# Padded keys for the latent attention, four mixer buffers, earlier query packs and table loads

### What is the reference?

```python
# block 0 mixer: mLSTM, 4 heads of 32
log_d = where(tri, (cs - cs.T)[1:, 1:] + ig.T, neg); m = max(log_d, -1); d = exp(log_d - m)
c = q @ (k.T / sqrt(dh)) * d
n = maximum(sum(c, -1), exp(-m)); h = c / (n + eps) @ v        # then an RMS norm of each head
# block 2 attention: one chosen context row per query, one key-value head, 16 query heads of 8
qp = q @ Wq.T; idx = argmax(qp @ kv.T, -1); mk, mv = split(kv[idx] @ Wkv.T, 2)
out = softmax(qh @ mk.T / sqrt(dh)) @ mv
# block 2 feed-forward: first a latent self-attention, 16 heads of 4
Q, K, V = hs @ q_w + q_b, hs @ k_w + k_b, hs @ v_w + v_b
attn = softmax(Q[..., :4] @ K.T / sqrt(4)); mla_out = (attn @ V) @ o_w + o_b
# ... then 8 experts on mla_out; out = hs + 0.3 * moe_out
# layer norm ahead of each: (x - mean) / sqrt(var + 1e-5)
```

### Which lines change?

In the mixer the decay matrices of the four heads get a buffer each and are weighted in place; the clamp's transposes get another bank and are copied after the last weighting; the weight pieces are converted in another order, the fourth one in the next stage, ahead of its tanh. In the attention on chosen keys both first query packs are made before the wait for the chosen keys, whose placement is a step of its own. For the chosen and the latent attention the table with exp is loaded before the first projections are converted, not after. The latent attention uses padded keys: group 0 is copied by VectorE, groups 1 to 3 are placed by transfers, each after its pack; its filler products are gone, and the last attention's keys are placed when the latent one is done. The roots of the latent stage's layer norm come before the last attention's values are copied.

```diff
 WARM_UP = 8
-WARM_OWN = 2
 PIECE = 1024
...
-def ln_scalar(nc, k, act, i, prep=()):
+def ln_scalar(nc, k, act, i, prep=(), late=()):
     for p in prep:
...
         ln_std(nc, k, act, i)
+    for p in late:
+        p.scalar(act)
     for t in range(T):
...
             self.piece(nc, sp, p)
-        sp.wait_ge(attentions[1].done, 1)
+        attentions[2].place_own(nc, sp)
+        sp.wait_ge(attentions[2].done, 1)
         attentions[3].place_keys(nc, sp)
...
     wide = k.P32[:, 0, :]
-    dT = [k.P32[:, i, 0:W3] for i in range(2)]
-    cT = [k.P32[:, i, 512:512 + W3] for i in range(2)]
+    dT = [k.P32[:, i, at:at + W3] for at in (0, 512) for i in range(2)]
     Vm = k.P32[:, 2, 0:T * NH * (HD + 1)].rearrange("p (t h e) -> p t h e", t=T, h=NH)
...
     lg_bank = lambda r: k.ps[:, 4 + r, :]
-    cols_psum = k.ps[:, 0, 400:400 + 4 * NH]
+    cols_psum = [k.ps[:, b, 400:400 + 2 * NH] for b in (0, 3)]
     out = k.ps[:, 4, 0:T * NH * (HD + 1)].rearrange("p (t h e) -> p t h e", t=T, h=NH)
...
             pe.wait_ge(s_c, r + 1)
-            c = cT[r % 2]
+            c = dT[r]
             nc.tensor.matmul(out[:, 0, r, :], c[:, 0:P], Vm[:, 0, r, :], start=True, stop=True)
...
             for t in range(T):
-                at = NH * (2 * i + t)
-                ins = nc.tensor.transpose(cols_psum[:, at:at + NH], src[:, t * P:(t + 1) * P], k.ident[0:NH, 0:NH])
+                ins = nc.tensor.transpose(cols_psum[i][:, NH * t:NH * (t + 1)], src[:, t * P:(t + 1) * P], k.ident[0:NH, 0:NH])
             ins.then_inc(s_tp, 1)
...
         nc.scalar.activation(em, m_, ACT.Exp, scale=-1.0).then_inc(s_em, 1)
-        L.make_hi(nc, act, 1, scale=False)
         act.wait_ge(s_cols, 1)
...
             act.wait_ge(s_lg, r + 1)
-            if r >= 2:
-                act.wait_ge(s_c, r - 1)
             lg = lg_bank(r)
-            nc.scalar.activation(dT[r % 2][:, 0:N], lg[:, 0:N], ACT.Exp, bias=aT[:, 0, r:r + 1])
-            nc.scalar.activation(dT[r % 2][:, N:W3], lg[:, N:W3], ACT.Exp, bias=aT[:, 1, r:r + 1]).then_inc(s_d, 1)
+            nc.scalar.activation(dT[r][:, 0:N], lg[:, 0:N], ACT.Exp, bias=aT[:, 0, r:r + 1])
+            nc.scalar.activation(dT[r][:, N:W3], lg[:, N:W3], ACT.Exp, bias=aT[:, 1, r:r + 1]).then_inc(s_d, 1)
+        L.make_hi(nc, act, 1, scale=False)
         nc.scalar.preload_act_table_set("sqrt_and_others")
-        L.make_hi(nc, act, 2, scale=False)
         act.wait_ge(s_n, 1)
         nc.scalar.activation(squares, out[:, :, :, 0:HD], ACT.Square).then_inc(s_sq, 1)
-        L.make_hi(nc, act, 3, 0, 2, scale=False)
+        L.make_hi(nc, act, 2, 0, 2, scale=False)
         act.wait_ge(s_ss, 1)
         nc.scalar.activation(ss, ss, ACT.Sqrt).then_inc(s_rs, 1)
-        L.make_hi(nc, act, 3, 1, 2, scale=False)
+        L.make_hi(nc, act, 2, 1, 2, scale=False)
         act.wait_ge(L.s["consts"], 16)
...
         dve.wait_ge(s_tp, 1)
-        nc.vector.tensor_copy(k.small[:, 0:half], cols_psum[:, 0:half]).then_inc(s_cols, 1)
+        nc.vector.tensor_copy(k.small[:, 0:half], cols_psum[0]).then_inc(s_cols, 1)
         L.scale_lo(nc, dve, 0)
-        dve.wait_ge(s_tp, 2)
-        nc.vector.tensor_copy(k.small[:, half:2 * half], cols_psum[:, half:2 * half])
         for r in range(NH):
+            if r == NH - 1:
+                dve.wait_ge(s_tp, 2)
             dve.wait_ge(s_st, r + 1)
             dve.wait_ge(s_d, r + 1)
-            if r >= 2:
-                dve.wait_ge(s_o, r - 1)
-            nc.vector.scalar_tensor_tensor(cT[r % 2], k.ps[:, r, 0:W3], SCALE, dT[r % 2], ALU.mult, ALU.mult).then_inc(s_c, 1)
+            nc.vector.scalar_tensor_tensor(dT[r], k.ps[:, r, 0:W3], SCALE, dT[r], ALU.mult, ALU.mult).then_inc(s_c, 1)
+        st.link(dve, nc.vector.tensor_copy(k.small[:, half:2 * half], cols_psum[1]))
         L.scale_lo(nc, dve, 1)
...
         f.turned_scalar(act)
+        L.make_hi(nc, act, 3, scale=False)
         f.exp_scalar(act)
...
             self.s_v, self.s_vc = [k.sem(f"{tag}_values{x}") for x in ("", "_copied")]
+            self.s_own = k.sem(f"{tag}_first_keys_placed")
+            self.s_places = [None] + [k.sem(f"{tag}_keys_placed{g}") for g in range(1, GROUPS)]
         if self.mqa:
...
-    def rows(self, j):
-        return self.head(j) if self.own else slice(0, P)
-
     def head_keys(self, g, j):
-        return self.K[self.head(j), g, :] if self.own else self.k.KZ[:, 0 if self.mqa else g, j, :]
+        return self.k.KZ[:, 0 if self.mqa else g, j, :]
+    def place_own(self, nc, sp):
+        k = self.k
+        for g in range(1, GROUPS):
+            sp.wait_ge(self.s_prep, self.b_prep + g + 1)
+            for j in range(HG):
+                sp.dma_start(k.KZ[self.head(j), g, j, :], self.K[self.head(j), g, :]).then_inc(self.s_places[g], 16)
...
         for j in js:
+            if self.own and g == 0 and j == 2:
+                pe.wait_ge(self.s_own, 1)
+            if self.own and g and j == 0:
+                pe.wait_ge(self.s_places[g], 16 * HG)
             if 4 * g + j >= 2:
...
             for t in range(T):
-                ins = nc.tensor.matmul(k.ps[:, j % 2, t * N:(t + 1) * N], k.Qs[self.rows(j), g, t * P:(t + 1) * P],
+                ins = nc.tensor.matmul(k.ps[:, j % 2, t * N:(t + 1) * N], k.Qs[:, g, t * P:(t + 1) * P],
                                        self.head_keys(g, j), start=True, stop=True)
...
                 ins = nc.tensor.matmul(k.ps[:, 2 + j, t * N:(t + 1) * N], self.head_keys(g, j)[:, t * P:(t + 1) * P],
-                                       k.Qaug[self.rows(j), g % 2, :], start=True, stop=True)
+                                       k.Qaug[:, g % 2, :], start=True, stop=True)
         ins.then_inc(self.s_st, 1)
...
                 self.max_scores(pe, g + 1, (2, 3))
-            if self.own and g + 1 < GROUPS:
-                if g:
-                    pe.wait_ge(self.s_ex, self.b_ex + 2 * g - 1)
-                warm_up(nc, k, WARM_OWN, 2)
             self.scores_T(pe, 2 * g)
...
         nc, k = self.nc, self.k
+        if self.keys != "ctx":
+            nc.scalar.preload_act_table_set("exp_and_others")
         for g in range(2 if self.keys == "ctx" else 3):
             self.proj_hi(act, g)
-        nc.scalar.preload_act_table_set("exp_and_others")
+        if self.keys == "ctx":
+            nc.scalar.preload_act_table_set("exp_and_others")
         if self.mqa:
...
                                                  k.hi[:, 4 + g % 2, :], ALU.add, ALU.add)
-        if self.mqa and g == 0:
-            for j in range(2, HG):
-                ins = nc.vector.tensor_copy(k.KZ[self.head(j), 0, j, :], self.chosen_keys[self.head(j), :])
+        if self.own and g == 0:
+            k.dve_steps.link(dve, ins)
+            for j in range(HG):
+                ins = nc.vector.tensor_copy(k.KZ[self.head(j), g, j, :], self.K[self.head(j), g, :])
+                if j % 2:
+                    ins.then_inc((self.s_prep, self.s_own)[j // 2], 1)
+            return
+        if self.mqa and g < 2:
+            return
         ins.then_inc(self.s_prep, 1)
+    def place_chosen(self, dve):
+        nc, k = self.nc, self.k
+        dve.wait_ge(self.s_sel, 1)
+        for j in range(2, HG):
+            ins = nc.vector.tensor_copy(k.KZ[self.head(j), 0, j, :], self.chosen_keys[self.head(j), :])
+        ins.then_inc(self.s_prep, 2)
...
         self.pack(dve, 1)
+        if self.mqa:
+            self.place_chosen(dve)
         self.maxima(dve, 0, range(2 if self.own else 0, HG))
...
         ins.then_inc(self.s_oh, 1)
-        dve.wait_ge(self.s_sel, 1)
...
     def scalar(act):
-        ln_scalar(nc, k, act, a.ln, prep)
+        ln_scalar(nc, k, act, a.ln, late=prep)
         a.scalar(act)
...
         nc.scalar.activation(k.attnT[0:rows, :], k.ps[0:rows, 0, 0:N], ACT.Copy).then_inc(lat.s_T, 1)
```

### What does the profiler show before the change?

The page is one execution under the profiler, slowest core; times in us unless marked ns, Lnnn a source line. Parts: engine busy times, 40 slices in busy tenths (PEclk is TensorE's granted clock), DMA queues, the critical chain, the costliest instruction groups (busy, mean ns, idle before and its releaser), DMA issues.

```text
span 251.5 us, 4769 instructions; the slowest of 8 cores (249.0 to 251.5 us)
## 1 busy us (share of the span) xinstructions
PE 225.8 (90%) x1713; PEld 149.4 (59%) x1713; DVE 172.5 (69%) x518; ACT 161.8 (64%) x312; POOL 52.2 (21%) x104
## 2 busy tenths in 40 slices
PE   6899799988899999999889799988999798799973
PEld 2477599973445589999854444552235695354562
DVE  4559966997991878887886971377713535891796
ACT  3679898953678877579736477283376744668630
POOL 7000223550473023547700100001000000010000
PEclk9999999999999999999999999995579999999999
DMA  4999819950034003993000000100000000000000
GB/s 114 248 387 293 280 31 250 319 200 1 0 96 156 3 0 100 268 231 96 0 3 0 0 3 0 27 16 0 3 0 4 0 0 3 0 0 4 0 3 21
DMA packets 6575, 19.87 MB, mean 79 GB/s; under 512 B 1044, under 2 KB 3220, under 8 KB 6040
## 3 DMA queue, kind: packets, MB, share of 16 engines
q1 hardware_dynamic: 6552, 19.57, 26.5%
HBM read 18.91 MB, written 0.13 MB: 76 GB/s over the span
## 4 chain that ended last, share of the span: by engine, by line
PE 55%; DVE 27%; ACT 9%; issue 5%; DMA 2%; SPq 1%; DVEq 0%; ACTq 0%
PE ps L568 12%; DVE small L1388 9%; PE ps L1231 7%; PE ps L825 7%; PE ps L612 6%; PE ps L1217 5%; PE ps L108 4%; PE ps L1190 4%; DVE x L906 3%; DMA consts<-in_consts 2%; ACT w_hi L170 2%; DVE xn L86 2%; PE ps L1160 2%; DVE P L894 2%; PE ps L1241 1%
## 5 line engine op out<-in xcount | busy, mean ns | idle before, releaser
L1388 DVE TENSOR_REDUCE small<-ps 128x2 f32<-128x512 f32 x64 | 41.5, 688 | 5.3 <-PE ps L1190 5.1
L108 PE MATMUL ps<-zeros 128*128 128x512 f16 x148 | 40.3, 402 | 3.0 <-POOL zeros L1793 1.8
L1348 ACT ACTIVATE P<-ps 128x1024 f32<-128x1024 f32 x28 | 28.3, 1024 | 21.2 <-PE ps L1217 21.0
L825 PE MATMUL ps<-w_down,P 128*128 128x128 f32 x244 | 32.6, 278 | 4.3 <-DVE x L906 2.5
L568 PE MATMUL ps<-x_hi,w_hi 128*128 128x256 f16 x129 | 35.2, 273 | 0.5 <-issue 0.4
L906 DVE SCALAR_TENSOR_TENSOR x<-ps,G,x 128x128 f32<-128x128 f32 x96 | 29.2, 346 | 9.0 <-PE ps L825 7.9
L568 PE MATMUL ps<-x_lo,w_hi 128*128 128x256 f16 x129 | 35.2, 273 | 0.0
L568 PE MATMUL ps<-x_hi,w_lo 128*128 128x256 f16 x129 | 35.2, 272 | 0.0
L825 PEld LDWEIGHTS ps<-w_down,P 128*128 128x128 f32 x244 | 29.5, 192 | 6.3 <-issue 5.8
L181 POOL TENSOR_TENSOR w_lo<-ring,w_hi 128x256 f16<-128x256 f32 (+2 forms) x22 | 27.3, 1260 | 28.0 <-ACT ring L172 26.7
L108 PEld LDWEIGHTS ps<-zeros 128*128 128x128 f16 x148 | 14.6, 105 | 17.1 <-issue 2.8
(11 more groups left out here) (286 smaller groups left out, 382.3 us busy)
## 6 DMA issues: line engine op xcount, KB each, us to landing
ring<-in_l1f_up SPq DMA_DIRECT2D x9, 512.0 KB, 4.7
w_down<-in_l1f_dn SPq DMA_DIRECT2D x1, 2304.0 KB, 18.7
ring<-in_l0f_up SPq DMA_DIRECT2D x4, 512.0 KB, 10.5
w_down<-in_l0f_dn SPq DMA_DIRECT2D x1, 2048.0 KB, 20.9
l0f_aux<-in_l0f_aux SPq DMA_DIRECT2D x1, 1108.0 KB, 14.7
w_down<-in_l2f_dn SPq DMA_DIRECT2D x1, 1024.0 KB, 9.4
ring<-in_l2f_up SPq DMA_DIRECT2D x2, 512.0 KB, 8.3
w_l2m<-in_l2m SPq DMA_DIRECT2D x1, 724.5 KB, 9.6
```

The source lines that it names most:

```text
L108: nc.tensor.matmul(k.ps[:, bank, :], k.shift_zeros[:, 0:P], k.shift_zeros[:, :], start=True, stop=True)
L825: ins = nc.tensor.matmul(y[:, n * N + t * P:n * N + (t + 1) * P], h[:, i * N + t * P:i * N + (t + 1) * P], k.dn[self.tag][:, blk * P:(blk ...
L1348: nc.scalar.activation(k.P32[:, u % 4, :], s, ACT.Exp, scale=self.scale).then_inc(self.s_ex, 1)
L1388: nc.vector.tensor_reduce(self.mx[:, g % 2, :, j], k.ps[:, j % 2, :].rearrange("p (t n) -> p t n", t=T), X_AXIS, ALU.max).then_inc(self.s_ ...
```

### How fast was the old version?

| what | value |
|---|---|
| time, median of 3 runs | 253.33 us (253.16 to 254.29) |
| the profiled execution's own time; its span | 253.48 us; 251.5 us (cores 249.0 to 251.5) |
| busy share of the span | TensorE 90%, VectorE 69%, ScalarE 64%, GpSimd 21% |
| chain of waits, by engine | TensorE 55%, VectorE 27%, ScalarE 9% |
| mean granted TensorE clock per core | 0.965 to 0.979 |
| granted TensorE clock by fortieths of the span (6.3 us) | 0.9 or more in all but three: 0.5, 0.5 and 0.7 from 170 to 189 us |
| row maxima (L1388), 64 of them | 41.5 us, 688 ns each |
| filler products (L108), 148 of them | 40.3 us, 402 ns each |
| transfer of one head's keys into KZ, 16 KB | 1.8 us from issue to landing (median of 32) |
| stages in this profile | mixer to about 24 us, choice of keys 130 to 138 us, latent attention 161 to 190 us, last attention 212 to 233 us |

### Faster or slower?

The kernel now needs 2.0% more time.

| | before | changed |
|---|---|---|
| median time | 253.65 us | 258.53 us |
| ratio to before, 95% interval | | 1.0201 (1.0169 to 1.0234) |
| profiled execution: its time; span of the slowest core | 253.48; 251.5 us | 258.69; 256.4 us |
| mixer: start of the last step (x), median of cores | 23.19 us | 22.34 us |
| first experts: layer-norm transposes to the next stage's, median | 34.34 us | 34.66 us |

The kernel is slower. Laid side by side, the stages show one large loss, 6.5 us on the median core in the latent attention, a small one of 0.32 us in the first experts, and small gains in the other stages ahead of the latent attention. (Counted from the first projection on, and not from the first transpose, the loss is 6.9 us: the second transpose now follows 0.11 us behind the first and not 0.45 us, which is a gain of the earlier roots.)

The account below looks back on a forecast made before the run. The prediction took half-clock TensorE to set the pace where the change acts most, the latent attention. Gains of 2.8 there, 0.7 mixer, 0.3 choice of keys and 0.4 roots sum to 4.2 us: 249.1 us, range 247.0 to 251.8.

Parts of the forecast that it names:

- The stage before is held at half clock: Latent attention: TensorE sets the pace at clock 0.60 over 168 to 173 us; padded keys should hold the clock mostly.
- 6.9 us between the two attentions: Latent attention took 24.7 us, the last one 17.8 with padded keys; not all of the 6.9 us returns.
- 1.5 us are allowed for the waits: Latent attention: TensorE idles behind key transfers of 1.8 us each; 1.5 us allowed, which leaves a gain of 3.2.
- A short clock dip, 0.4 us: Latent attention: of the 3.2 us left, 2.8 is taken as gain, to allow for a short clock dip.
- The strongest way to a slower time: Latent attention: three key waits of about 2 us plus half-clock products, no fillers, 256 us; slower by over 0.5%: 0.06.
- Mixer 1.1 us sooner: Mixer: first weighting and table load 1.1 to 1.6 us sooner; weight conversion before experts' tanh costs 0.4; 0.7 gained.
- Choice of keys 0.3 us: Choice of keys: a 1.28 us table load leaves the path, gaining 0.3 as fillers hold TensorE; early query packs add little.
- The roots of the layer norm 0.4 us: Latent stage's layer norm: the roots no longer wait behind a value copy, gaining 0.4 us.

### Why was the prediction wrong?

The kernel became slower, 258.53 us against 253.65 (ratio 1.0201), where 249.1 us had been forecast. The main cause is the way in which the padded keys of the latent attention get to their place. Groups 1 to 3 are placed by four transfers each, TensorE waits for two of these sets, and behind the idle time it runs at half clock. The attention, from its layer-norm transposes to its normalization, took 33.7 us on the median core, before 27.2. Three variants of the changed kernel split this; the last two compute another attention than the reference's, with products of the same sizes:

| latent attention | stretch, median core | kernel | ratio to before |
|---|---|---|---|
| before: 32-row products, no placing | 27.2 us | 253.65 us | |
| changed: padded keys by transfers | 33.7 us | 258.53 us | 1.0201 |
| the same, 28 filler products in the two waits | 29.5 us, clock 1.0 | 253.91 us | 1.0014 |
| padded keys without transfers (all groups use group 0's) | 26.1 us | 250.83 us | 0.9882 |
| the same, 11 fillers | 25.4 us, clock 1.0 | 249.81 us | 0.9839 |

At full clock the waits cost 29.5 - 25.4 = 4.1 us; the half clock that follows them costs 33.7 - 29.5 = 4.2 us more; padded keys that nothing has to bring, at full clock, gain 27.2 - 25.4 = 1.8 us on a median core, 0.34 us of which belong to the earlier roots (below). These are differences along one row of runs, so they add up to the 33.7 us by construction. The 4.2 us rest on two runs that differ in the fillers alone. The two behind the 4.1 us differ in the transfers and in the number of fillers; the 14 of the first wait did not lengthen it, as group 1's products start 10.94 us behind the stage's transposes with them and 10.96 without. Behind the 1.8 us the rows, the clock and the fillers changed together.

Point by point:

- *The stage before is held at half clock, and padded 128-row keys would run at full clock.* The first half held in part: over 168 to 173 us, the stretch on which the forecast leaned, the clock was 0.60, but VectorE was busy for 4.78 of the 5 us and TensorE for 3.48, and from 168.2 to 171.7 us the chain of waits runs through VectorE. The second held in part too: without transfers and with fillers the clock was 1.0; without transfers and without fillers it fell on six of eight cores; with VectorE copying all keys it was still 0.50 to 0.56 over 168 to 174 us, and the kernel took 254.23 us. What the forecast took over from the last attention was its clock, but that stage waits for no transfer between its products.
- *6.9 us between the two attentions, of which VectorE's packs and copies leave 4.8 before waits and clock dip.* This was too much as well. With no transfers and the clock at 1.0 the latent attention took 25.4 us in place of 27.2, a gain of 1.8 us. What else makes the latent attention longer than the last one was not split further.
- *The other groups' keys travel by transfers of 1.8 us each; 1.5 us are allowed for the waits.* This step failed. It took the time of one transfer for that of four. SyncE issues one every 0.6 us, so the last of four is issued 1.8 us behind the first and lands some 3.6 us after the pack; two such waits stood on the chain (idle 3.07 and 3.34 us), 4.1 us in net cost at full clock where 1.5 had been allowed. With ScalarE issuing two of the four, each wait was about 1 us shorter and the kernel took 255.53 us. The row of issues could be read before: the kernel before placed the last attention's keys in the same way, and its trace had every issue at about 0.59 us:

```profile
L1140 SPq DMA_DIRECT2D KZ<-K x32: 512/591/602, 25.7 to 165.9; - x32
```

- *A short clock dip, 0.4 us.* This hung on the step before and failed with it: 4.2 us. The Trainium skill, in "TensorE: Matmul & The Clock Gate", section "HAM oscillation — how this bites in real kernels", describes a kernel in which each wait for a transfer lets the clock fall, so that the next products start at half rate. The changed kernel's trace agrees: TensorE was busy for 0.98 us of the 3 from 168 us on, and the granted clock was 0.61 and 0.50 in the two windows of 3 us behind them.
- *The strongest way to a slower time: waits of about 2 us each, the clock fallen, no fillers, 256 us.* This was what happened, with two waits of 3.7 to 3.9 us from pack to product in place of three of 2. Any slower time had been given 6 chances in 100, too few for a mechanism that needed only one wrong duration.
- *Mixer 1.1 us sooner, 0.4 given back by the weight piece ahead of the experts' tanh.* The mechanism was right, the size a little high: the first weighting came 1.5 us sooner on the median core, the table load 0.9 and the last step of the mixer 0.85, and the experts took 0.32 us longer. But in each profile of the changed mixer one or two of eight cores finished it later than any core before (23.8 to 24.3 us where most had 22.3, and 22.8 to 23.6 before); in the changed kernel's own profile it was the slowest core. In eight of these nine cases TensorE's products at the start of the mixer ran slowly, which no core of the kernel before shows. Here is the same line on the changed kernel's core 4, the late one, and on its core 5 (durations least, median and most); the windows give both cores a clock of 1.00 there. Why it is slow on some cores was not tried.

```profile
L284 PE MATMUL ps<-xnT,ctxT x8: 629/710/792, 8.8 to 9.4; 32*128 32x256 f32 x8
L284 PE MATMUL ps<-xnT,ctxT x8: 374/426/478, 7.6 to 7.9; 32*128 32x256 f32 x8
```

- *Choice of keys 0.3 us.* Measured 0.57. The table load is off the chain, where fillers now stand. The second query pack, which before ended 0.05 us ahead of the first reduction, is now made sooner; whether the other 0.27 us come from it was not tried.
- *The roots of the layer norm 0.4 us.* As forecast, though the first transpose hides it. From the normalization before to the first transpose the gain is 0.06 us, since TensorE's six fillers now set its start; but both tiles are ready by then, so the second transpose follows 0.11 us behind the first and not 0.45, and the first projection comes 6.21 us behind the normalization in place of 6.61. The transposes of core 2, before and changed:

```profile
160.92 0.78 PE L120 MATMUL ps<-early,xn 128*128 128x128 f32 x2
160.61 0.38 PE L119 MATMUL ps<-early,xn 128*128 128x128 f32 x2
```

With the latent attention's direct keys and fillers put back, the rest of the change gave no gain in the time: 254.35 us, ratio 1.0023 (0.9989 to 1.0057), though the median core entered the latent stage 1.3 us sooner. Half of the cores then had the half clock for longer, 29.6 us for the attention in place of 27. Why that happens on more cores than before was not tried. In the other direction, keys that cost no transfer, with fillers, gave the kernel 0.9839 of the time before, about the gain that had been forecast for the whole change: part of it is that no core then had the half clock in this stage at all, where two of eight had it for longer before.

### What carries over to other kernels?

Several small transfers that one product waits for are not one transfer: count issues, one behind another on their queue, plus the landing of the last, and read both from any transfer of that kind that the trace already has. Whoever takes the fillers out of a stage in which TensorE waits should ask what its clock will do at each remaining wait; here 28 fillers in two waits gave back 4.2 us of the stage without shortening either wait by more than 0.3 us. And when the time is that of the slowest of several cores, a gain on the median core counts only if the late cores have it too. Last, a stage's start should be marked where its dependent work begins: the first of two transposes hid a gain that the second one had.

### What did the runs show of the hardware?

- An SBUF-to-SBUF transfer of one head's keys (16 KB, 32 rows) held SyncE's queue for 0.51 to 0.83 us, median 0.59, and landed 1.75 us after the start of its issue. ScalarE's issues of the same transfer took 0.52 to 0.87 us on one core and up to 1.29 us on another, median 0.65, and its transfers landed in 1.9 to 2.7 us. Splitting the row between the two still shortened the wait from pack to product from 3.7 to 2.7 us, and brought the kernel from 1.0201 to 1.0092 of the time before. The Trainium skill, "DMA: Bandwidth & Descriptors", section "Rules for kernel authors", says that spreading transfers over issuing engines brings no bandwidth and only saves issue time; the shorter wait is that saving.
- Placed by VectorE, the same 32 x 256 f16 copy took 0.22 us. Four of them, 0.9 us, are far shorter than four transfers, though they occupy an engine that bounds the stage.
- The granted clock fell from 1.0 to 0.50 at 169 us in the kernel before, on a core whose TensorE had been busy for 2.11 of the 3 us ahead of the fall, with no idle stretch longer than 1 us, as well as in idle stretches of 3 us in the changed kernel. Once down, it came back at different times on cores that run the same program: with the direct keys put back the attention took 26.8 to 27.4 us on four cores and 29.5 to 29.6 us on the other four; before, it was late on two of eight.
- The clock also fell on some cores only at the start of the first experts: over 27 to 31 us it was 0.57 on one core of the changed kernel and 1.00 on another. The first experts took 35.6 to 35.8 us on the three cores of that profile whose clock records have this dip, and 34.7 us on the five others.
